# Three selector-building steps per group in a graph kernel's edge pass, with half of the destination one-hots on ScalarE

## What was changed

- `BUILD` goes from (1, 1) to (1, 2): three building steps in each group from group 32 on. By the program's formulas 510 steps instead of 340 stand in the pass, 20 in the tail, and 78 instead of 248 in the building stage. The first tile used without a store is number 33 instead of 22. `IN_A` leaves 18 instead of 63 batches of gathered rows in the building stage; 81 instead of 36 come in the stage behind it.
- There are three selector buffers instead of two in the pass (`RING0`). The third lies in `spare`, whose parts later hold the vectors of the convolutions; these are loaded after the last step of the tail.
- In the pass, the first selector of a step is made by four comparisons with a pointer operand (128x128 each) instead of one tensor_tensor of 128x512.
- Four of the eight destination one-hots of a group are made by ScalarE, as relu(1 - (rel - i)^2), signalled by `far_made`.
- `build_act` takes the steps of the other half (`(g + h, 1 - h)`), and `build_pe` stands ahead of `apart` instead of behind it.

```diff
-RING0 = 2
+RING0 = 3
-BUILD = (1, 1)
+BUILD = (1, 2)
-IN_A = 7 * BATCHES
+IN_A = 2 * BATCHES
...
-        W14 = sb("W14", [P, 2 * F])
+        spare = sb("spare", [P, 8 * F])
+        W14 = spare[:, 6 * F:8 * F]
...
+        early_a.append(spare[:, 0:PPS * P].rearrange("p (q a) -> p q a", q=PPS))
+        early_k.append(spare[:, PPS * P:PPS * (P + KEYS)].rearrange("p (q k) -> p q k", q=PPS))
...
                     sp.wait_ge(s["oh_ready"][b], g // 2)
+                    sp.wait_ge(far_made, 2 * (g - 2) + 2)
...
+                sp.wait_ge(sel_used, S1)
+                for n, name in LATE_VEC:
+                    sp.dma_start(vec[n][:, :], c[name].partition_broadcast(P)).then_inc(ld_const, 16)
...
+            def late_one_hots(g):
+
+                s, b = passes[0], g % 2
+                act.wait_ge(s["rel_ready"][b], 48 * (g // 2 + 1))
+                if g > 1:
+                    act.wait_ge(s["acc_done"][b], g // 2)
+                for j in range(KU, K):
+                    done = act.activation(oh[b][:, j, :], iota_row[:, :], ACT.Square, bias=relp[b][:, j:j + 1], scale=-1.0)
+                done.then_inc(far_made, 1)
+                act.wait_ge(far_made, 2 * g + 1)
+                act.activation(oh[b][:, KU:K, :], oh[b][:, KU:K, :], ACT.Relu, bias=V[b][:, 0, C_ONE:C_ONE + 1], scale=-1.0)\
+                   .then_inc(far_made, 1)
...
-                        for at in STEP_AT.get((g, h), ()):
+                        for at in STEP_AT.get((g + h, 1 - h), ()):
                             build_act(at)
                         if h == 0:
                             store_window(g)
+                            if g + 1 < NG:
+                                late_one_hots(g + 1)
...
                     if g > 1:
                         pe.wait_ge(s["R_ready"][b], g // 2 + b)
+                else:
+                    pe.wait_ge(far_made, 2 * g + 2)
...
+                        for at in STEP_AT.get((g, h), ()):
+                            build_pe(at)
                         if g + 1 < NG:
                             apart(g + 1, h)
-                        for at in STEP_AT.get((g, h), ()):
-                            build_pe(at)
...
-                for j in range(K):
+                for j in range(KU):
                     done = dve.tensor_scalar(oh[b][:, j, :], iota_row[:, :], relp[b][:, j:j + 1], None, ALU.is_equal)
...
-                dve.tensor_tensor(sel_a, iota_row[:, :].unsqueeze(1).broadcast_to([P, PPS, P]),
-                                  f[:, 0, first:first + PPS].unsqueeze(2).broadcast_to([P, PPS, P]), ALU.is_equal)
+                if at >= S0:
+                    dve.tensor_tensor(sel_a, iota_row[:, :].unsqueeze(1).broadcast_to([P, PPS, P]),
+                                      f[:, 0, first:first + PPS].unsqueeze(2).broadcast_to([P, PPS, P]), ALU.is_equal)
                 for q in range(PPS):
                     e = first + q
+                    if at < S0:
+                        dve.tensor_scalar(sel_a[:, q, :], iota_row[:, :], f[:, 0, e:e + 1], None, ALU.is_equal)
```

More of the change, by code:

```diff
@@ L249, in build_program @@
         neg = sb("neg", [P, P])
-        W14 = sb("W14", [P, 2 * F])
+        spare = sb("spare", [P, 8 * F])
+        W14 = spare[:, 6 * F:8 * F]
         WG = [sb("WG1", [P, F]), sb("WG2", [P, F])]
-        vec = {n: sb("v_" + n, [P, F]) for n in ("b1", "w2", "b4", "c1", "gm1", "bt1", "c2", "gm2", "bt2")}
+        vec = {n: sb("v_" + n, [P, F]) for n in ("b1", "w2", "b4")}
+        LATE_VEC = (("c1", "L1_gnn_b1"), ("gm1", "L1_gnn_gamma1"), ("bt1", "L1_gnn_beta1"),
+                    ("c2", "L1_gnn_b2"), ("gm2", "L1_gnn_gamma2"), ("bt2", "L1_gnn_beta2"))
+        vec.update({n: spare[:, i * F:(i + 1) * F] for i, (n, _) in enumerate(LATE_VEC)})
         b2col = sb("b2col", [P, 1])
@@ L430, in build_program @@
                   dict(zip(shared.split(), conv[2].values()))]
+        far_made = sem("far_made")
         hot_made, starts_made, starts_mm = sem("hot_made"), sem("starts_made"), sem("starts_mm")
@@ L1104, in _ @@
                 node_rows(0)
+                late_one_hots(0)
                 for g in range(NG):
@@ L1864, in dve_dense @@
                 for now in range(END1):
+                    if now == CHAIN[1][0]:
+                        dve.wait_ge(ld_const, 16 * 18)
                     if now < TA:
```

## What the kernel has to compute

```python
N, F, E = 6250, 128, 206250              # nodes, features, edges (sorted by dst)
h = relu(layernorm(x))
# first layer: a gated difference per edge
theta = h[dst] - h[src]
w = sigmoid(relu(theta @ W1 + b1) @ W2 + b2)
agg = segment_sum(w * theta, dst)
x = x + agg + indeg * (h @ W4 + b4)
# second layer: two normalised graph convolutions
h = relu(layernorm(x))
for n in (1, 2):                          # conv: out = D^-1/2 A D^-1/2 (h W) + b
    h = layernorm(conv(h, W, b, src, dst, edge_weight)) * gamma + beta
    if n == 1: h = relu(h)
return x + h
```

## Where the time went without the edit

| | before |
|---|---|
| time, median of 3 (lowest to highest) | 3691.51 us (3687.98 to 3694.19) |
| the profiled execution: time, span | 3692.8 us, 3690.8 us |
| TensorE busy | 3006.1 us (81%) |
| VectorE busy | 2452.5 us (66%) |
| GpSimd busy | 2452.6 us (66%) |
| ScalarE busy | 1200.0 us (33%) |
| indirect DMAs of the pass (line 842) | 1616, 996 ns each |
| mean DMA rate | 198 GB/s |

### Profiler output for the unedited kernel

One profiled execution on the slowest core, in us unless ns is written; L12 is line 12 of the kernel. 1 busy time (PEld: TensorE's weight loads), 2 busy tenths in 40 slices (PEclk: granted clock), 3 DMA queues, 4 the chain that ended last, 5 costly groups with the idle time before them and its releaser, 6 DMA issues.

```text
span 3690.8 us, 78073 instructions
## 1 busy us (share of the span) xinstructions
PE 3006.1 (81%) x26341; PEld 2919.7 (79%) x26341; DVE 2452.5 (66%) x11219; ACT 1200.0 (33%) x3417; POOL 2452.6 (66%) x2461
## 2 busy tenths in 40 slices
PE   3566677777777777777777777999999999999998
PEld 3466677777776777777777777899888999999998
DVE  4444577777777777777777777999998333344443
ACT  3233444445444444444444444222222000000000
POOL 1577777777777777777777773655554453577775
PEclk8788889899999899998999897999999999999999
DMA  5566656666676666666666664434344777777786
GB/s 151 158 156 163 161 157 191 188 198 199 194 196 200 187 193 189 193 192 187 199 195 198 197 201 122 144 135 143 111 145 151 283 294 286 265 294 289 285 305 218
DMA packets 416377, 730.39 MB, mean 198 GB/s; under 512 B 157969, under 2 KB 295521, under 8 KB 407895
## 3 DMA queue, kind: packets, MB, share of 16 engines
q1 hardware_dynamic: 280604, 443.33, 35.5%
q0 software_dynamic: 104128, 267.61, 26.3%
q10 hardware_dynamic: 31248, 14.48, 1.5%
HBM read 566.75 MB, written 178.24 MB: 202 GB/s over the span
## 4 chain that ended last, share of the span: by engine, by line
POOL 28%; PE 22%; DVE 17%; issue 13%; DMA 11%; ACT 6%; SPq 3%; ACTq 0%; POOLq 0%; DVEq 0%
POOL rows L842 18%; PE psA L1301 10%; POOL V L865 10%; DMA rows<-table,idx 5%; DVE psE L1648 4%; DVE rows L1774 4%; DMA A<-sums 3%; ACT V L1001 2%; PE psO L1273 2%; PE psN L1273 2%; PE psE L1212 2%; PE psE L1317 2%; DVE rows L1770 2%; DVE oh L1638 2%; PE psA L1225 1%
## 5 line engine op out<-in xcount | busy, mean ns | idle before, releaser
L842 POOL DMA_INDIRECT rows<-table,idx x1616 | 1610.2, 996 | 497.9 <-issue 471.3
L865 POOL DMA_INDIRECT V<-table,relr x792 | 799.4, 1009 | 480.1 <-issue 220.8
L1212 PE MATMUL psE<-rows,neg 128*128 128x128 f32 x3232 | 492.8, 299 | 297.1 <-DMA rows<-table,idx 296.7
L1212 PEld LDWEIGHTS psE<-rows,neg 128*128 128x128 f32 x3232 | 423.9, 205 | 328.9 <-DMA rows<-table,idx 328.2
L1225 PE MATMUL psA<-V,oh 128*128 128x131 f32 x3232 | 497.2, 302 | 68.8 <-ACT V L1001 68.7
L1001 ACT ACTIVATE V<-rows,V 128x128 f32<-128x128 f32 x1616 | 516.9, 390 | 13.1
L1225 PEld LDWEIGHTS psA<-V,oh 128*128 128x128 f32 x3232 | 451.9, 213 | 77.7 <-issue 45.7
L1648 DVE SCALAR_TENSOR_TENSOR psE<-psE,v_w 128x128 f32<-128x128 f32 x1616 | 419.6, 320 | 103.3 <-PE psE L1212 101.5
L996 ACT ACTIVATE V<-z,b2col 128x4 f32<-128x4 f32 x404 | 121.8, 301 | 1036.5 <-DVE psE L1648 1025.2
L1208 PE MATMUL psE<-pwin,ohT 128*128 128x128 bf16 x4848 | 363.7, 229 | 15.7 <-DMA pwin<-pwin_d 15.7
L1208 PEld LDWEIGHTS psE<-pwin,ohT 128*128 128x128 bf16 x4848 | 332.0, 104 | 24.9 <-issue 15.9
(11 more groups left out here) (190 smaller groups left out, 4788.3 us busy)
## 6 DMA issues: line engine op xcount, KB each, us to landing
A<-s_d SPq DMA_DIRECT2D x30, 3136.0 KB
H<-s_d SPq DMA_DIRECT2D x30, 3136.0 KB
relr<-relr_d SPq DMA_DIRECT2D x202, 256.0 KB
s_d<-A SPq DMA_DIRECT2D x57, 768.0 KB
s_d<-H SPq DMA_DIRECT2D x57, 768.0 KB
rows<-table,idx POOLq DMA_INDIRECT x1616
pwin<-pwin_d SPq DMA_DIRECT2D x202, 96.0 KB
s_d<-A SPq DMA_DIRECT2D x19, 832.0 KB
```

The lines of the kernel that those rows point to most:

```text
L842: pool.indirect_dma_start(out=rows[u][:, j, :], out_offset=None, in_=tables[0], in_offset=bass.IndirectOffsetOnAxis(ap=idx[b][:, h * KU + ...
L865: pool.indirect_dma_start(out=g_slot[u][:, j, :], out_offset=None, in_=tables[n], in_offset=bass.IndirectOffsetOnAxis(ap=e_src[tile_no % 2 ...
L1212: done = pe.matmul(psE[h][:, j, :], neg[:, :], rows[u][:, j, 0:F], start=False, stop=(j == KU - 1))
```

## On the chip

The edit cost 9.2% of the run time.

The changed kernel takes 4032.7 us (median; 4021.49 to 4037.69), against 3690.95 us (3687.98 to 3694.19) before. The ratio is 1.092, 95% interval 1.089 to 1.095: it is 342 us slower. The profiled execution has a span of 4035.8 us, 345 us more than before.

A forecast was written before the change was run, and what follows sets the result against it. Bound by different engines per stage: GpSimd's gathers in the edge pass (10.5 us per group), then selector building at 2.17 us a step, then matmuls. Sum: 3691 - 204 + 85 = about 3572 us, range 3520 to 3660 us.

The forecast's parts named there:

- The time behind the pass falls by 368 - 164 = 204 us: After the edge pass: 170 building steps leave, saving 368 us; added matmul tiles and batches cost about 164 us; net -204 us.
- ScalarE, going from about 5 to 7.4 us a group, should stay behind VectorE and GpSimd: In the edge pass: ScalarE's work rises from about 5 to 7.4 us a group without setting the pace.
- The strongest way to a slower kernel: In the edge pass: blocked VectorE stretches groups to 11.8 us, costing 221 us; kernel about 3708 us; chance of slower 0.08.
- The pass pays 0.3 to 0.9 us per group for the third step: In the edge pass: three steps instead of two add 0.3 to 0.9 us per group, likeliest 0.5, +85 us over 170 groups.
- VectorE goes from 7.9 to about 9.5 us per group: In the edge pass: three steps instead of two raise VectorE's work from 7.9 to about 9.5 us of a 10.5 us group.
- GpSimd's gathers slow down from 1.00 to 1.03 us: In the edge pass: each GpSimd gather lengthens from 1.00 to about 1.03 us as VectorE gets busier.

## Review

### Why the prediction was wrong

The forecast was 3572 us, range 3520 to 3660 us, with 0.89 for faster; measured were 4032.7 us against 3691 us.

**The main cause** is a new wait in the queue of loads, forced by the buffer count of one small tile. The change makes ScalarE the last reader of `relp` (the relative destinations of a group's edges, 8 columns), of which there are two buffers, so the queue waits for ScalarE's one-hots of two groups back before it fetches the next group's inputs: 1670 us in 199 waits. VectorE's wait for them rose from 92 to 469 us, GpSimd stood 195 us for its indices, and a group of the edge pass went from 10.5 to 13.5 us. With four buffers for `relp`, the queue waiting for the one-hots of four groups back and nothing else different, the changed kernel took 3696.85 instead of 4032.7 us. With ScalarE's one-hots and their waits alone put into the kernel before, it took 4050.51 us, and with four buffers there as well, 3683.23 us.

Point by point:

- *The time behind the pass falls by 368 - 164 = 204 us, since 170 building steps leave it and 11 tiles and 45 batches come to its matmuls.* Right: from the last eviction of the pass to the end it went from 1427 to 1222 us. Both terms came out: the last selectors are made 214 us behind the pass instead of 582 (368 us less), and what follows them went from 845 to 1008 us (164 us more).
- *ScalarE, going from about 5 to 7.4 us a group, should stay behind VectorE and GpSimd.* This is the step that failed. Its work came out as forecast, 7.3 us a group with four `relp` buffers. But I only added up that work and compared it with the length of a group, and the diff's new line in the load queue, a wait for `far_made`, was not priced at all. ScalarE is busy 54% of the pass in the changed kernel, and still holds up the groups, because the loads wait until it reaches one point of its program. With the wait but none of the work, the kernel with all one-hots on VectorE went from 3629 to 3834 us. In the pass of two steps the work of ScalarE did no harm once four buffers of `relp` kept it from holding the queue (3683 us). In the pass of three steps the kernel with these buffers took 3697 us, and with all eight one-hots on VectorE and no such wait 3629 us: there ScalarE's share still cost 68 us, and why stays open.
- *The strongest way to a slower kernel was VectorE stretched to 11.8 us per group, "blocked in order by loads and by ScalarE's longer queue", at 3708 us.* It named the blocking, but as a matter of VectorE's load. A group took 13.5 us, not 11.8. In the changed kernel VectorE is busy 347 of 500 us in the pass, less than before (378), and it is slow because it stands waiting.
- *The pass pays 0.3 to 0.9 us per group for the third step, likeliest 85 us in all.* Too small for this kernel. The changed kernel paid 550 us; 342 us of that left with four `relp` buffers (pass end 2814 to 2472 us), and 208 us remained, 1.2 us a group over 170 groups. With all eight one-hots on VectorE it was 146 us, 0.86 us a group, which lies in the range. One wait that bears on it was in the trace before: VectorE stood 296 us for the sums of node tiles, and I put no number on it. With the sums loaded one group earlier (on top of four `relp` buffers) the pass ended at 2237 us and the kernel took 3457.48 us. This experiment was not made in the kernel with two steps, so how much of its 239 us belongs to the third step is not shown. That VectorE with three steps has too little time left to catch up after each stop fits these numbers, and is argued, not shown.
- *VectorE goes from 7.9 to about 9.5 us per group.* About right: 399 us busy over 42.9 groups, 9.3 us, in the changed kernel with four `relp` buffers.
- *GpSimd's gathers slow down from 1.00 to 1.03 us as VectorE gets busier.* Wrong in direction: 0.96 us in the changed kernel, and 0.96 us too where VectorE is 91% busy. The last section has the rows.

### What to carry to other kernels

When part of an engine's work moves to another engine, list the tiles that this part reads, and who refills them: the new reader's place in its own program becomes a condition of the load, and all that stands behind that load in its queue waits too. Price that wait by the time from the reader's signal to the landing (here 1.3 us of issues and 3.1 us to land), and if it is near the slack, give the tile more buffers; here two more copies of a tile of 8 columns were worth 336 us. The profile lists the load queue's own waits; the one for ScalarE was 1670 us. Then ask again whether the move pays: with three steps per group all eight one-hots on VectorE were 68 us faster than half of them on ScalarE with four buffers. Before filling an engine to 90%, take away the stops in its order of work: here VectorE, 80% busy in the pass, stood 314 us for one kind of load, and asking for it one group earlier took 239 us off the kernel.

### What the runs showed of the hardware

A gather's length did not go by how busy VectorE was alone. In the pass of the kernels with tensor_tensor comparisons a gather took 1.00 us (two steps, VectorE 76% busy) and 0.99 us (69% busy, and 58% with the queue held by ScalarE); with three steps and pointer comparisons in their place it took 0.96 us, even with VectorE 89% and 91% busy. These lines from the middle of the pass are of the kernel with two steps, `relp` in four buffers and tensor_tensor comparisons:

```profile
L845 POOL DMA_INDIRECT rows<-table,idx x379 | 374.7, 989 | 122.1 <-issue 111.9 <-ACT V L1004 10.1
```

and of the kernel with three steps, pointer comparisons and early sums:

```profile
L854 POOL DMA_INDIRECT rows<-table,idx x389 | 374.6, 963 | 122.0 <-issue 114.0 <-ACT V L1013 7.5 <-DMA idx<-in_src 0.6
```

In the building stage of the changed kernel, where the comparisons are tensor_tensor again and VectorE is 89% busy (2850 to 3050 us), a gather takes 1.12 us. It is another gather, of the rows for the convolutions, and takes 0.95 us in the stage behind, with VectorE 41% busy (3100 to 3600 us). The Trainium skill, page "GPSIMD Engine Reference", section "1. Specifications", says that GpSimd shares its SBUF interfaces with VectorE, with contention when a VectorE instruction runs in a 2-port mode or has two SBUF inputs. By that rule a tensor_tensor, with two SBUF inputs, can slow a gather, and the pointer form, with one, only in a 2-port mode; no row shows the mode. These numbers agree with it, but the kernels differ in the number of steps too, and no run changed the form of comparison alone.
